# Gated layers: shift transfer in two parts, later loads in shares, statistics one chunk ahead, last low part by VectorE

## The edit

The 127-row transfer becomes one of 112 rows and one of 15. The later loads are issued behind the shift transfers: `w_next` behind that of chunk 1, the nine transfers of `ahead` in shares of two behind those of chunk 1 and on, and SyncE waits for them after the last. VectorE takes the statistics of chunk k + 1 in slot k, after the high and low parts of chunk k and before the residual sum, and GpSimd the power after its low parts; the normalizing moves from blocks 2 and 3 to blocks 0 and 1. The low part of the last block is made by VectorE. VectorE no longer waits for the constants at its start. Slot 7 is written out beside slots 0 and 8; the loop holds slots 1 to 6.

```diff
@@ -1484,23 +1484,27 @@
         const_in, w2_in = sem("const_in"), sem("w2_in")
         next_in, next_high, next_low, ahead_in = sem("next_in"), sem("next_high"), sem("next_low"), sem("ahead_in")
         wh_done, wl_done, half_set = sem("wh_done"), sem("wl_done"), sem("half_set")
-        names = ("one", "xs", "st", "ag", "ve", "rs", "hn", "th", "hf", "hhi", "hlo", "um", "gl", "uf", "uh", "ul", "y", "x3")
+        names = ("one", "xs", "st", "ag", "ve", "rs", "hn", "th", "hf", "hhi", "hlo", "um", "gl", "uf", "uh", "ul", "last", "y", "x3")
         (one_set, xs_in, st_done, ag_done, ve_done, rs_done, hn_done, th_done, hf_done, hhi_done, hlo_done, um_done,
-         gl_done, uf_done, uh_done, ul_done, y_done, x3_done) = [sem(n) for n in names]
+         gl_done, uf_done, uh_done, ul_done, last_done, y_done, x3_done) = [sem(n) for n in names]
 
         def slots(eng, slot):
             slot(0)
-            with eng.Fori(1, NC) as k:
+            with eng.Fori(1, NC - 1) as k:
                 slot(k)
+            slot(NC - 1)
             slot(NC)
 
         def live(c):
             return not isinstance(c, int) or 0 <= c < NC
+
+        Q = P - 16
 
         def shifted(sp, k):
             t = k * TPC
             sp.dma_start(xs[:, :, 0:P], X[:, t:t + TPC, 0:P]).then_inc(xs_in, 16)
-            sp.dma_start(xs[1:P, :, P:E], X[0:P - 1, t:t + TPC, P:E]).then_inc(xs_in, 16)
+            sp.dma_start(xs[1:Q + 1, :, P:E], X[0:Q, t:t + TPC, P:E]).then_inc(xs_in, 16)
+            sp.dma_start(xs[Q + 1:P, :, P:E], X[Q:P - 1, t:t + TPC, P:E]).then_inc(xs_in, 16)
             if k == 0:
                 sp.wait_ge(one_set, 1)
                 sp.dma_start(xs[0:1, 1:TPC, P:E], X[P - 1:P, 0:TPC - 1, P:E]).then_inc(xs_in, 16)
@@ -1523,18 +1527,17 @@
             shifted(sp, 0)
             for dst, src in ((b1_sb, b_1), (ln_sb, ln_cols), (id_sb, ident)):
                 sp.dma_start(dst[:, :], src).then_inc(const_in, 16)
-
             sp.dma_start(stage[:, :], w_2).then_inc(w2_in, 16)
-            if w_next is not None:
-                sp.dma_start(w_f[:, :], w_next).then_inc(next_in, 16)
-            for dst, src in ahead:
-                sp.dma_start(dst, src).then_inc(ahead_in, 16)
-            if ahead:
-                sp.wait_ge(ahead_in, 16 * len(ahead))
-
+            share = -(-len(ahead) // (NC - 1))
             for k in range(1, NC):
                 sp.wait_ge(hn_done, TPC * k)
                 shifted(sp, k)
+                if k == 1 and w_next is not None:
+                    sp.dma_start(w_f[:, :], w_next).then_inc(next_in, 16)
+                for dst, src in ahead[(k - 1) * share:k * share]:
+                    sp.dma_start(dst, src).then_inc(ahead_in, 16)
+            if ahead:
+                sp.wait_ge(ahead_in, 16 * len(ahead))
 
         @block.gpsimd
         def _(pool):
@@ -1542,20 +1545,24 @@
             pool.wait_ge(half_set, 1)
 
             def slot(k):
+                def scale(k):
+                    pool.wait_ge(ve_done, k + 1)
+                    upto(pool, hn_done, TPC * k)
+                    pool.tensor_tensor(rstd[:, :], ve[:, :], half[:, :], ALU.pow).then_inc(rs_done, 1)
+
                 c = k - 1
-                for m in range(HC):
-                    if live(c):
+                if isinstance(k, int) and k == 0:
+                    scale(0)
+                if live(c):
+                    for m in range(HC - 1):
                         pool.wait_ge(uh_done, c * HC + m + 1)
                         if m == 0:
 
                             upto(pool, y_done, c)
-                        r = uses(m)
-                        pool.tensor_tensor(u_lo[r, m, :], uf[r, m % 2, :], u_hi[r, m, :].bitcast(F32), ALU.subtract
+                        pool.tensor_tensor(u_lo[:, m, :], uf[:, m % 2, :], u_hi[:, m, :].bitcast(F32), ALU.subtract
                                            ).then_inc(ul_done, 1)
-                    if live(k) and m == 1:
-                        pool.wait_ge(ve_done, k + 1)
-                        upto(pool, hn_done, TPC * k)
-                        pool.tensor_tensor(rstd[:, :], ve[:, :], half[:, :], ALU.pow).then_inc(rs_done, 1)
+                if live(k + 1):
+                    scale(k + 1)
             slots(pool, slot)
 
         @block.scalar
@@ -1623,8 +1630,10 @@
                                   (1, range(HC)), (3, range(HC))):
                         tok = slice(a * P, (a + 1) * P)
                         for m in ms:
-                            if a in (0, 2):
-                                pe.wait_ge(ul_done, c * HC + m + 1)
+                            if m == HC - 1:
+                                pe.wait_ge(last_done, c + 1)
+                            elif a in (0, 2):
+                                pe.wait_ge(ul_done, c * (HC - 1) + m + 1)
                             last = product3(pe, bank_y[:, a, :], u_hi[:, m, tok], u_lo[:, m, tok], w2_hi[:, m, :],
                                             w2_lo[:, m, :], m == 0, m == HC - 1)
                     last.then_inc(y_done, 1)
@@ -1639,25 +1648,29 @@
             dve.tensor_copy(u_hi[:, HC - 1, :], uf[:, 0, :]).then_inc(one_set, 1)
             dve.tensor_copy(u_lo[:, HC - 1, :], uf[:, 1, :]).then_inc(one_set, 1)
             dve.wait_ge(one_set, 5)
-            dve.wait_ge(const_in, 3 * 16)
-
             def gated(c, m):
                 n, r, b = c * HC + m, uses(m), block_of(m, 1)
                 dve.wait_ge(um_done, c * NB + b + 1)
                 dve.wait_ge(gl_done, n + 1)
                 if m >= 2:
-                    dve.wait_ge(ul_done, n - 1)
+                    dve.wait_ge(ul_done, c * (HC - 1) + m - 1)
+                elif m == 1:
+                    upto(dve, last_done, c)
                 else:
-                    upto(dve, ul_done, c * HC)
+                    upto(dve, ul_done, c * (HC - 1))
                 dve.scalar_tensor_tensor(out=uf[r, m % 2, :], in0=bank_u[b % UR][r, :], scalar=b1_sb[r, b:b + 1],
                                          in1=gl[r, m % 2, :], op0=ALU.add, op1=ALU.mult).then_inc(uf_done, 1)
                 dve.wait_ge(uf_done, n + 1)
                 if m == 0:
                     upto(dve, y_done, c)
                 dve.tensor_copy(u_hi[r, m, :], uf[r, m % 2, :]).then_inc(uh_done, 1)
+                if m == HC - 1:
+                    dve.wait_ge(uh_done, n + 1)
+                    dve.tensor_tensor(u_lo[r, m, :], uf[r, m % 2, :], u_hi[r, m, :].bitcast(F32), ALU.subtract
+                                      ).then_inc(last_done, 1)
 
             def measure(k):
-                dve.wait_ge(xs_in, 48 * (k + 1))
+                dve.wait_ge(xs_in, 64 * (k + 1))
                 for a in range(TPC):
                     dve.bn_stats(stats[:, a, :], xs[:, a, :]).then_inc(st_done, 1)
 
@@ -1678,17 +1691,17 @@
 
             def slot(k):
                 c = k - 1
-                for m in range(HC):
-                    if live(c):
+                if isinstance(k, int) and k == 0:
+                    measure(0)
+                    aggregate(0)
+                    for a in range(TPC):
+                        normalize(0, a)
+                if live(c):
+                    for m in range(HC):
                         gated(c, m)
-                    if live(k):
-                        if m == 0:
-                            measure(k)
-                        elif m == 1:
-                            aggregate(k)
-                        elif m in (2, 3):
-                            normalize(k, 2 * m - 4)
-                            normalize(k, 2 * m - 3)
+                        if live(k) and m < 2:
+                            normalize(k, 2 * m)
+                            normalize(k, 2 * m + 1)
                 if live(k):
                     for e in range(EC):
                         dve.wait_ge(hf_done, k * EC + e + 1)
@@ -1700,6 +1713,9 @@
                         dve.wait_ge(hhi_done, k * EC + e + 1)
                         dve.tensor_tensor(h_lo[:, e, :], hf[:, e, :], h_hi[:, e, :].bitcast(F32), ALU.subtract
                                           ).then_inc(hlo_done, 1)
+                if live(k + 1):
+                    measure(k + 1)
+                    aggregate(k + 1)
                 if isinstance(k, int) and k == 0:
                     dve.wait_ge(wh_done, 1)
                     dve.tensor_tensor(w2_lo[:, :, :].rearrange("p a b -> p (a b)"), stage[:, :],
```

## What the kernel has to compute

```python
def shift_token(t):
    t1, t2 = jnp.split(t, 2, axis=-1)
    t2 = jnp.pad(t2, ((0, 0), (1, 0), (0, 0)))[:, :-1]
    return jnp.concatenate([t1, t2], axis=-1)
...
def _layer(x, wqkv, qs, ksc, wo, lg, lb, w1, b1, w2, b2):
    ...
    x = x + o @ wo
    h = shift_token(x)
    mu = h.mean(-1, keepdims=True)
    var = h.var(-1, keepdims=True)
    h = (h - mu) / jnp.sqrt(var + 1e-05) * lg + lb
    h = h @ w1 + b1
    a, g = jnp.split(h, 2, axis=-1)
    h = a * jax.nn.gelu(g, approximate=False)
    x = x + h @ w2 + b2
    return x
...
xn = _layernorm(x, axis=-1)
s = _L0_attn_ref(xn, ...)
g = _silu(_L0_ffn_ref(xn, ...))
x = x + s * g
```

## Baseline

| what | value |
|---|---|
| time, median of 3 runs | 3438.68 us (3431.89 to 3445.53) |
| profiled execution, its own time | 3436.42 us |
| its span | 3434.6 us |
| PE busy | 3019.9 us (88%) |
| DVE busy | 2397.2 us (70%) |
| ACT busy | 1715.1 us (50%) |
| POOL busy | 977.9 us (28%) |
| mean granted TensorE clock | 0.952 |

### Its profile

How to read it: one execution, slowest core, us unless ns; L and a number is a source line. 1 busy time by engine, 2 the same in 40 slices (tenths; PEclk the granted TensorE clock), 3 DMA queues, 4 the chain that set the end, 5 groups by cost and what they waited for, 6 DMA issues and landing times. The chain is left out here.

```text
span 3434.6 us, 75969 instructions
## 1 busy us (share of the span) xinstructions
PE 3019.9 (88%) x31408; PEld 1860.6 (54%) x31408; DVE 2397.2 (70%) x4022; ACT 1715.1 (50%) x3173; POOL 977.9 (28%) x1011
## 2 busy tenths in 40 slices
PE   7799999999999999999868999957987899985796
PEld 6443333334433333344457777746776777764675
DVE  7699999986879997875246666645655666663555
ACT  4277777887768888888223333312223333321222
POOL 7410000000110000001135555522435555542333
PEclk9799999999999999999989999988998999997898
DMA  7520001000020000000220000001000000003001
GB/s 241 141 63 17 9 9 46 9 9 17 25 69 17 9 9 10 5 8 8 92 72 20 20 18 17 33 7 48 18 23 26 14 21 20 15 27 115 22 19 51
DMA packets 76866, 121.77 MB, mean 35 GB/s; under 512 B 9478, under 2 KB 41220, under 8 KB 75908
## 3 DMA queue, kind: packets, MB, share of 16 engines
q1 hardware_dynamic: 72452, 110.94, 10.6%
q10 hardware_dynamic: 4096, 6.30, 0.7%
HBM read 74.47 MB, written 33.55 MB: 31 GB/s over the span
## 5 line engine op out<-in xcount | busy, mean ns | idle before, releaser
L652 DVE TENSOR_REDUCE mp<-ps_m 128x2 f32<-128x1024 f32 (+3 forms) x1152 | 1275.0, 1134 | 188.3 <-PE ps_m L703 131.2
L630 ACT ACTIVATE probs<-ps_s 128x512 f32<-128x512 f32 (+3 forms) x2304 | 1162.3, 561 | 368.1 <-PE ps_s L727 335.0
L743 PE MATMUL ps_o<-probs,vall 128*32 128x256 f32 (+3 forms) x9216 | 703.5, 377 | 15.9 <-POOL probs L607 9.6
L727 PE MATMUL ps_s<-qst,kst 64*128 64x512 f32 (+3 forms) x2304 | 590.6, 481 | 5.4 <-ACT probs L630 4.1
L703 PE MATMUL ps_m<-kst,qst 64*128 64x512 f32 (+3 forms) x2304 | 478.8, 399 | 33.9 <-DVE mp L652 16.4
L727 PEld LDWEIGHTS ps_s<-qst,kst 64*128 64x128 f32 x2304 | 239.5, 185 | 454.8 <-ACT probs L630 398.2
L743 PEld LDWEIGHTS ps_o<-probs,vall 128*32 128x32 f32 x9216 | 184.4, 108 | 337.6 <-issue 174.3
L703 PEld LDWEIGHTS ps_m<-kst,qst 64*128 64x128 f32 x2304 | 231.9, 191 | 78.6 <-DVE mp L652 59.3
L596 POOL TENSOR_TENSOR msplit<-negm,mzero 128x16 fp32r<-128x16 f32 x32 | 7.2, 225 | 902.6 <-DVE negm L658 902.6
L1022 POOL TENSOR_TENSOR a_rot<-a_scr 128x512 f32<-128x512 f32 x128 | 163.7, 1279 | 322.4 <-DVE a_scr L1378 322.4
L607 POOL TENSOR_SCALAR_AFFINE_SELECT probs<-probs 128x256 f32<-128x256 f32 x256 | 103.5, 409 | 504.6 <-ACT probs L630 504.5
(11 more groups left out here) (187 smaller groups left out, 5263.3 us busy)
## 6 DMA issues: line engine op xcount, KB each, us to landing
a_tab<-in_rope SPq DMA_DIRECT2D x32, 512.0 KB
q_parts<-pparts SPq DMA_DIRECT2D x32, 256.0 KB, 4.2
k_parts<-pparts SPq DMA_DIRECT2D x32, 256.0 KB, 3.9
qst<-q_parts SPq DMA_DIRECT2D x64, 128.0 KB, 2.7
o_raw<-o_sb SPq DMA_DIRECT2D x32, 256.0 KB, 2.1
X<-in_x SPq DMA_DIRECT2D x8, 512.0 KB, 6.2
kst<-k_parts SPq DMA_DIRECT2D x32, 128.0 KB, 4.0
qst<-q_parts SPq DMA_DIRECT2D x64, 64.0 KB, 2.6
```

The source lines that it names most:

```text
L630: act.activation(probs[:, s % PR, h, off:C], sslots[n % SR][:, off:C], ACT.Exp, scale=float(D) ** -0.5).then_inc(exp_done, 1)
L652: dve.tensor_reduce(mp[b % 2][:, h:h + 2, cc:cc + 1], slot[:, :, 0:width], AX.X, ALU.max).then_inc(max_read, 1)
L727: pe.matmul(sslots[n % SR][:, off:C], kst[g % 2][rows, hp, i * P:(i + 1) * P], qst[q_slot(b)][rows, hp, off:C], start=True, stop=True).the ...
L743: last = pe.matmul(ps_o[32 * h:32 * h + VW, lo:hi], vall[:, i, (g * GH + h) * DV:(g * GH + h) * DV + VW], probs[:, s % PR, h, lo:hi], star ...
```

## Expected

TensorE was taken to set the pace in the gated layers, so only its own waits count. Terms of 20, 21, 24 and 3 us sum to 68 us, 3438.7 - 68 = 3371 us; predicted 3370 us, between 3348 and 3394.

## On the chip

The edit saved 2.8% of the run time.

The changed kernel takes 3344.18 us (median of 4 runs, 3335.36 to 3347.89) against 3441.3 us (median of 4): ratio 0.9718, 95% interval 0.9688 to 0.9748, so 87 to 107 us less.

A forecast was written before the change was run, and what follows sets the result against it.

The forecast's parts named there:

- Start of each layer: Start of both gated layers: issue behind the 127-row shift falls from 12.43 to about 1 us; about 10 us each, 20 in all.
- First chunk of the second layer: Second gated layer, first chunk: loads put behind the shift, in shares, return about 21 us of a 22.9 us bank-space wait.
- First chunk of the first layer: First gated layer, forecast as second chunk: most of a 3.6 us wait of the same kind goes, 3 us.
- Later chunks: Both gated layers: earlier statistics and VectorE's low part end waits for normalized rows and GpSimd; 24 of 27.6 us.
- The case against: Row offset makes the shift slow; TensorE stalls some 5 us per chunk, 70 us over 14; same 0.05, slower 0.02.

## Afterwards

### Why the direction was right and the size was not

The forecast added up four terms to 68 us; the two gated layers lost 91.8 us in the traces. The main cause of the gain is the split of the 127-row shift transfer into 112 and 15 rows. Put alone into the kernel before, it gives 3362.29 us, ratio 0.9785 (0.9769 to 0.9801), and 73.8 of the 91.8 us. Taken out of the changed kernel, it costs 68.4 us there. The rest is the later loads, issued in shares behind the shift (about 15 us on top of the split, by difference), and VectorE's dropped wait for the constants (3.3 us). The split, the shares and the dropped wait together, in the old order of the work, give 3344.11 us, against 3344.18 us for the whole change.

- **Start of each layer**, forecast at 10 us each, since the constants are issued only behind the held queue; measured at 14.2 and 14.1 (23.2 and 23.1 us from memset to first transposes, then 9.0 and 8.9). The hold was there: the issue behind the 127 rows took 12.43 us, and with the split alone the start is 12.3 us shorter in layer 1 and 12.4 in layer 2. But the constants were only one of two ways in which it reached TensorE: with the 127 rows whole in the changed kernel, where VectorE doesn't wait for the constants, the first statistics still waited for the shift itself until 17.8 us after the memset, against 18.3 and 18.5 us before the change. The issues were sized well (1.7 us forecast for the row-0 issue and the extra one, 0.75 and 0.92 us measured). Two things were left out of the size. The constants also land sooner behind their issue: 3.4 to 3.5 us after it for the identity matrix before, 1.8 us after the change. And VectorE no longer waits for them; with that wait put back the start was 10.8 us, 1.7 to 1.8 us later in each layer.
- **First chunk of the second layer**, forecast at 21 us by moving the later loads behind the shift, measured at 23.3 (41.2 to 17.9 us). The size is right, but the term names only one of two causes. With the split alone, and all the loads still ahead, the first product already fell to 29.6 us, and TensorE's wait for bank space from 22.9 to 10.3 us; with the 127 rows whole in the changed kernel, and the loads in shares, it took 28.3 us. So the stall was the loads and the slow transfer queued behind them, about half each. The loads are a cause: with all of them ahead of chunk 1 again in the changed kernel, 18.1 us of waiting came back, and the shift was issued 27.0 us after the first load. That they cost more there than the 10.3 us may lie in the new order, which takes the next statistics ahead of the first gated block; no run tests it.
- **First chunk of the first layer**, forecast at 3 us (as a wait of the second chunk; it stands in the first chunk's first product), measured at 3.7.
- **Later chunks**, forecast at 24 us, measured at 36.6. This is the step that failed, in cause and in size. The cause: TensorE's waits for the normalized rows and for GpSimd's low part of the last block were put down to the place of the statistics and to GpSimd, and their end to the new order and to VectorE's low part. The chain began at the transfer. In the kernel before, the statistics started 17.1 us after the issue of the shift, VectorE waited 2.0 us for it between two gated blocks, and so the normalizing and the last blocks were late, and GpSimd's last subtraction fell where it took 2.93 us; with the split alone it took 1.41. With the split alone a chunk took 24.8 us, as with the whole change; with the last low part back on GpSimd the kernel took 3337.39 us, ratio 0.9716 (0.97 to 0.9733), no slower than with VectorE.
- The size of that term: the profile's list of TensorE's waits gave 27.6 us for 14 chunks, of which the forecast held 3.6 to be hand-over time that stays. Between the issues of matmuls the gap before the transposes fell from 1.44 to 0.23 us, and the second product, first to last issue, from 9.77 to 8.5 us; with 0.06 us before the second product that is 2.6 us a chunk. The list counts a wait from the modelled end of the last matmul and not from where the next could have been issued: 1.04 us in the list, 1.21 us in fact; 0.90 us in the list, 1.06 us in fact (1.18 from issue to issue, less the 0.12 of a matmul). Some 0.2 us more of the second product were gaps too short for the list. Nothing of it stayed as hand-over time: after the change the list has no such wait in the later chunks.
- **The case against**, that the offset by one row and not the row count makes the shift slow, did not hold: 112 and 15 rows at the same offset go, together with the left half, at 233 GB/s and more, 127 rows at 19 to 20. With the 127 rows whole in the changed kernel, VectorE did stand at the next statistics, about 9 us in each later chunk, but TensorE felt only 1.7 us of it, not 5. The four PSUM banks used in turn are the likely cushion; no run changed their number.

Why 127 rows are slow is in line with the Trainium skill, "DMA: Bandwidth & Descriptors", section "Why a DMA increments its semaphore by 16 and not by 1": a transfer uses the largest number of DMA engines up to 16 that divides the slowest dimension of both its sides, so 127 partitions go to one engine. The trace agrees as far as it goes: 19 to 20 GB/s for the 127 rows, more than ten times less than the 128 rows of the left half before, and than 128, 112 and 15 rows together after. The row of the slow stretch (its last two numbers are the mean busy share of the 16 DMA engines and GB/s; the zeros are the idle compute engines) fits it too:

```profile
3139.00:3148.00 9.00, 0.00 (x0) 0.00 (x0) 0.00 (x0) 0.00 (x0) 0.00 (x0) 0.50 0.08 19
```

A share of 0.08 of 16 engines is the work of 1.3 engines; after the change the 3 us from 3102.5 have 0.66. That it was one and the same engine is not named by any row.

### What to carry to other kernels

A copy with an awkward row count, such as 127, is worth looking for in the DMA rates and in the issue time of the transfer behind it, even where the engine that it delays waits only 2 us for it: the delay is handed on to whoever comes next, and shows under other names. When several waits in a chunk end late, follow each back to the first one before pricing them apart. Take a wait's worth from issue to issue, not from the wait list, and issue bulk loads behind the small transfer that the next chunk needs.

### What the runs showed of the hardware that was not expected

In the kernel before, GpSimd's subtraction on 42 rows took 1.29 us in the first layer's last chunk, where no VectorE cast stood beside it, as much as one on 128 rows. In the chunks ahead of it, it took 2.93 us beside VectorE's two casts (0.74 us) and two subtractions (1.28 us), which ran through; with the split alone it took 1.41 us, and the casts took 1.85 us, the second of them 1.49. So the two engines held each other up, and which of them paid changed with the order of the work. In both traces the subtraction begins 0.16 us after the first cast, so the records don't tell which was let in first. The Trainium skill, "SBUF — State Buffer", section "Who interferes with whom", says that the two engines share an SBUF port pair, which one of them holds for a whole instruction while the other waits, where VectorE's instruction uses the shared ports. The numbers here agree: the 2.93 us ended 1.1 us after VectorE's last subtraction, and the cast of 1.49 us 0.3 us after the 1.41.

A slow transfer also held up the issue of the next one on its queue: that of row 0, 1.5 KB in a layer's first chunk, took 12.26 to 12.61 us behind the 127 rows and 0.67 to 0.77 us behind the 15.
